# Moving the second expert's choice, the ranks and the slots within a round of neighbourhood attention

### Which function is being tuned?

```python
h = tok_ref(x, W, b, gamma, beta)                       # (32, 252, 128)
h = h + attn_ref(layernorm(h), qkv_w, qkv_b, rpb, proj_w, proj_b)
...
# ffn_ref, on layernorm(h)
logits = xf @ Wg + bg
probs = jax.nn.softmax(logits, axis=-1)
_, top_idx = jax.lax.top_k(probs, 2)
mask = jnp.any(top_idx[:, :, None] == jnp.arange(8)[None, None, :], axis=1)
comb = probs * mask
for e in range(8):
    out = out + comb[:, e:e + 1] * (gelu(xf @ W1[e] + b1[e]) @ W2[e] + b2[e])
```

### What does the change do?

The first choice stays at the end of the round. The second choice moves into the next round, between the weighings of the first four groups. The ranks stand behind the whole spread and ahead of the scores, in one piece and in bank 5 in place of bank 3, so they wait for the weighing of the seventh group, which has read that bank. The slot operations follow the first half of the products (0 and 1), the softmax's subtraction (2) and the second half of the products (3 to 5). No operation is added or left out.

```diff
@@ scores(n)
-                wait(pe, s_slot, SLS * (sum(cs[-1] <= n - 3 for cs in GATED) - 1) + 1)
@@ spread(c, between)
                 for g in range(NG):
                     wait(pe, s_pv, NG * c + g - 1)
+                    if g == 0:
+                        wait(pe, s_slot, SLS * (sum(cs[-1] <= c - 3 for cs in GATED) - 1) + 1)
@@ PE
-            def ranks(i, first):
+            def ranks(i, c):
...
+                pe.wait_ge(s_g, GS * i + GS)
+                wait(pe, s_slot, SLS * i)
+                pe.wait_ge(s_pv, min(NG * c + NG - 1, NG * NC))
+                r = bank[5][0:TT, RANKS:RANKS + n * NE].rearrange("p (t e) -> p t e", t=n)
+                nc.tensor.matmul(r, before[:, :], chosen[:, 0:n, :], start=True, stop=False)
+                for t in range(1, n):
                     nc.tensor.matmul(r[:, t:n, :], ones16[:, :], chosen[:, 0:n - t, :], start=False, stop=False)
...
             def attention(c, par, inside):
...
-                    if g in (2, 3) and c - 2 in ENDS_WITH:
-                        ranks(ENDS_WITH[c - 2], g == 2)
...
+                if c - 2 in ENDS_WITH:
+                    ranks(ENDS_WITH[c - 2], c)
                 if inside(1):
                     scores(c + 1)
@@ DVE
             def attention(c, par, inside):
-                def slots_between(g):
-                    if c - 2 in ENDS_WITH and 4 <= g:
-                        for i in ((0,), (1,), (2, 3), (4, 5))[g - 4]:
-                            slot_step(ENDS_WITH[c - 2], i)
+                picked = ENDS_WITH.get(c - 2)
+                gated = ENDS_WITH.get(c - 1)
+
+                def second_picks(g):
+                    if picked is not None and g < 4:
+                        for i in ((1,), (2,), (3, 4), (5, 6))[g]:
+                            gate_pick(picked, 1, i)
 
                 if inside(0):
-                    weigh(c, par, slots_between)
+                    weigh(c, par, second_picks)
...
                 if inside(2):
                     products(c + 2, par, 0)
+                if picked is not None:
+                    slot_step(picked, 0)
+                    slot_step(picked, 1)
                 if inside(1):
                     softmax_less_max(c + 1)
+                if picked is not None:
+                    slot_step(picked, 2)
                 if inside(2):
                     products(c + 2, par, 1)
-                gated = ENDS_WITH.get(c - 1)
+                if picked is not None:
+                    for i in range(3, SLS):
+                        slot_step(picked, i)
...
                 if gated is not None:
-                    gate_pick_all(gated, 0)
+                    first_picks(gated)
                 if inside(1):
                     softmax_lower(c + 1)
-                if gated is not None:
-                    gate_pick_all(gated, 1)
                 if inside(0):
                     residual_shift(c)
```

More of the change, by code:

```diff
@@ L834, in gate_logits @@
                 ins.then_inc(s_lg, 1)
-            def ranks(i, first):
+            def ranks(i, c):
                 n = tiles_of(i)
[L839 to L845, removed]
+                pe.wait_ge(s_g, GS * i + GS)
[4 more added lines that the diff above has]
+                for t in range(1, n):
                     nc.tensor.matmul(r[:, t:n, :], ones16[:, :], chosen[:, 0:n - t, :], start=False, stop=False)
-                if not first:
-                    nc.tensor.matmul(r, ones16[:, :], view(counted, TT, 0, [0, n], [1, NE]), start=False, stop=True
-                                     ).then_inc(s_rank, 1)
+                nc.tensor.matmul(r, ones16[:, :], view(counted, TT, 0, [0, n], [1, NE]), start=False, stop=True
+                                 ).then_inc(s_rank, 1)
             def attention(c, par, inside):
@@ L1451, in gate_pick, with first_picks @@
                 ins.then_inc(s_pr if (j, i) == (0, 6) else s_hot if (j, i) == (1, 5) else s_g, 1)
-            def gate_pick_all(group, j):
+            def first_picks(group):
                 for i in range(1, 7):
-                    gate_pick(group, j, i)
+                    gate_pick(group, 0, i)
             def slot_step(group, i):
@@ L1462, in slot_step @@
                     V.tensor_tensor(slot[:, 0:n, :],
-                                    bank[3][0:TT, RANKS:RANKS + n * NE].rearrange("p (t e) -> p t e", t=n),
+                                    bank[5][0:TT, RANKS:RANKS + n * NE].rearrange("p (t e) -> p t e", t=n),
                                     view(region, TT, 0, [0, n], [1, NE]), ALU.add).then_inc(s_slot, 1)
@@ L1486, in attention @@
             def attention(c, par, inside):
-                def slots_between(g):
-                    if c - 2 in ENDS_WITH and 4 <= g:
-                        for i in ((0,), (1,), (2, 3), (4, 5))[g - 4]:
-                            slot_step(ENDS_WITH[c - 2], i)
+                picked = ENDS_WITH.get(c - 2)
[4 more added lines that the diff above has]
+                            gate_pick(picked, 1, i)
                 if inside(0):
-                    weigh(c, par, slots_between)
-                elif c - 2 in ENDS_WITH:
-                    for i in range(6):
-                        slot_step(ENDS_WITH[c - 2], i)
+                    weigh(c, par, second_picks)
+                else:
+                    for g in range(4):
+                        second_picks(g)
                 if inside(2):
                     products(c + 2, par, 0)
+                if picked is not None:
+                    slot_step(picked, 0)
+                    slot_step(picked, 1)
                 if inside(1):
                     softmax_less_max(c + 1)
+                if picked is not None:
+                    slot_step(picked, 2)
                 if inside(2):
                     products(c + 2, par, 1)
-                gated = ENDS_WITH.get(c - 1)
+                if picked is not None:
+                    for i in range(3, SLS):
+                        slot_step(picked, i)
                 if inside(-1):
```

### What does the profiler show before the change?

One profiled execution on the slowest core, in us unless ns is written; L12 is line 12 of the kernel. 1 busy time (PEld: TensorE's weight loads), 2 busy tenths in 40 slices (PEclk: granted clock), 3 DMA queues, 4 the chain that ended last, 5 costly groups with the idle time before them and its releaser, 6 DMA issues.

```text
span 830.2 us, 17245 instructions
## 1 busy us (share of the span) xinstructions
PE 633.5 (76%) x5057; PEld 417.5 (50%) x5058; DVE 635.9 (77%) x1284; ACT 414.7 (50%) x924; POOL 539.1 (65%) x520
## 2 busy tenths in 40 slices
PE   7965568889888889888889873049999999999000
PEld 3543125546535555445555443027877878787000
DVE  4657578898988988988899784238888888888265
ACT  3467435434555344555432333037777777777243
POOL 6468514556967878886887877716777777777200
PEclk9987579999989999998999997569999999999655
DMA  6444100000000000000000151522333333331597
GB/s 188 130 137 152 52 0 1 1 1 3 25 26 27 24 14 17 26 27 26 20 17 17 48 217 39 129 72 80 94 89 87 86 90 93 81 91 36 130 263 205
DMA packets 79301, 59.43 MB, mean 72 GB/s; under 512 B 8638, under 2 KB 73767, under 8 KB 78736
## 3 DMA queue, kind: packets, MB, share of 16 engines
q1 hardware_dynamic: 66800, 41.15, 17.7%
q0 software_dynamic: 10848, 16.81, 6.9%
q10 hardware_dynamic: 1600, 0.81, 0.4%
HBM read 31.80 MB, written 28.30 MB: 72 GB/s over the span
## 4 chain that ended last, share of the span: by engine, by line
PE 45%; DVE 22%; issue 11%; POOL 7%; ACT 7%; SPq 5%; DMA 3%; DVEq 0%; POOLq 0%; ACTq 0%
DVE qk L1326 8%; PE banks L800 5%; DVE chan L1365 5%; PE banks L801 5%; POOL slots L635 4%; PE banks L784 3%; PE banks L917 3%; PE banks L933 3%; PE banks L931 3%; PE banks L918 3%; PE banks L919 3%; PE banks L935 3%; PE banks L755 2%; POOL results L677 2%; SPq L528 2%
## 5 line engine op out<-in xcount | busy, mean ns | idle before, releaser
L647 POOL TENSOR_TENSOR chan<-chan 128x504 f32<-128x504 f32 (+1 forms) x96 | 153.4, 1618 | 83.2 <-DVE chan L1365 80.6
L677 POOL DMA_INDIRECT results<-pool_mem,ids x147 | 154.6, 1052 | 77.2 <-issue 47.0
L1365 DVE TENSOR_TENSOR chan<-banks,v 128x819 f32<-128x819 f32 x128 | 125.9, 1007 | 34.5 <-PE banks L801 32.0
L800 PE MATMUL banks<-p_hi,head_expand 128*128 128x504 f16 (+1 forms) x256 | 96.9, 379 | 55.1 <-issue 47.4
L635 POOL DMA_INDIRECT slots<-xrow,idx x96 | 95.3, 992 | 29.3 <-issue 25.6
L1186 ACT ACTIVATE chan<-banks,cols 128x384 f32<-128x384 f32 x196 | 103.8, 581 | 18.7 <-PE banks L919 7.9
L1589 DVE SCALAR_TENSOR_TENSOR chan<-chan 128x384 f16<-128x384 f32 x196 | 105.2, 557 | 4.5 <-ACT chan L1193 1.0
L1326 DVE TENSOR_TENSOR qk<-banks,k 128x2772 f32<-128x2772 f32 x32 | 97.0, 3035 | 8.1 <-ACT q_copy L1089 8.1
L931 PE MATMUL banks<-qk,chan 128*128 x588 | 102.5, 219 | 0.9 <-DVE chan L1589 0.8
L933 PE MATMUL banks<-qk,chan 128*128 x588 | 102.2, 219 | 0.0
L935 PE MATMUL banks<-qk,chan 128*128 x588 | 102.0, 219 | 0.0
(11 more groups left out here) (217 smaller groups left out, 1418.9 us busy)
## 6 DMA issues: line engine op xcount, KB each, us to landing
pool_mem<-slots SPq DMA_DIRECT2D x49, 198.0 KB
qk<-results SPq DMA_DIRECT2D x32, 252.0 KB
pool_mem<-in_L_ffn_W_dram SPq DMA_DIRECT2D x16, 256.0 KB, 3.0
w_halves<-pool_mem SPq DMA_DIRECT2D x32, 128.0 KB, 2.1
out_dram<-tokens SPq DMA_DIRECT2D x16, 252.0 KB
qk<-in_x_dram SPq DMA_DIRECT2D x15, 256.0 KB, 3.2
qk<-w_halves SPq DMA_DIRECT2D x1, 3072.0 KB, 11.7
results<-pool_mem,ids POOLq DMA_INDIRECT x147
```

The source lines that it names most:

```text
L647: G.tensor_tensor(into, into, more, ALU.add).then_inc(s_add, 1)
L677: pool.indirect_dma_start(out=results, out_offset=bass.IndirectOffsetOnAxis(ap=ids[(u - 2) % 4][:, k:k + 1], axis=0), in_=ys[u % 2][:, k, ...
L800: nc.tensor.matmul(dst, lhsT, p_hi[:, j0:j0 + nj, :], start=True, stop=False)
L1365: V.tensor_tensor(view(pv, C, SUB * g, [CT, KS], [1, SUB]), by_key(4 + 2 * (g % 2)), view(v[par], C, LP * b + SUB * t, [1, KS], [1, SUB]), ...
```

### How long did it take before?

| | value |
|---|---|
| time, median of 3 (lowest, highest) | 832.72 us (831.55, 835.12) |
| the profiled execution, its own time | 831.94 us |
| its span | 830.2 us |
| mean granted clock of PE | 0.881 |
| DVE busy, whole span | 635.9 us (77%) |
| PE busy, whole span | 633.5 us (76%) |
| POOL busy, whole span | 539.1 us (65%) |
| DVE busy in 329 to 353 us, a round that ends in the slots of a pair | 23.12 of 24.00 us |
| DVE busy in 353 to 377 us, the round after | 21.57 of 24.00 us |
| PE busy in 329 to 353 us | 20.04 of 24.00 us |
| POOL busy in 329 to 353 us | 19.71 of 24.00 us |

### Faster or slower?

Slower: a run takes 3.3% more time than it did.

The changed kernel takes 858.91 us (median; 858.01 to 863.16) against 832.13 us before: the ratio is 1.0326, with a 95% interval of 1.0282 to 1.037. That is 26.8 us more, in a kernel that does the same operations. The profiled execution took 858.01 us, its span is 856.3 us, and the mean granted clock of PE is 0.875 (0.881 before).

What follows compares the result with a forecast made beforehand. The prediction took DVE to set the pace, busy for 23.12 us of 24.00. An added 1.0 to 1.3 us a pair over seven pairs, 7 to 9 us, led to 839.5 us, with a range of 834.5 to 844.

Steps and rivals of the forecast that it cites:

- The second choice costs nothing where it stood: At its old place, its 1.5 us were said to cost nothing, as the third weighing still waits 0.16 us for PE.
- Operations 3 to 6 cost 0.9 to 1.0 us, at 0.23 to 0.26 us each: Second choice's last four operations, behind the third weighing on DVE: said to add 0.9 to 1.0 us.
- The products start at about the same time: With the slots gone from the weighings, DVE's products were to start at about the same 348.1 us.
- The slots come on top with 1.3 us, and the ranks push the scores so that the maximum waits 0.1 us more: Six slot operations add an estimated 1.3 us; ranks push the scores to about 347.6, adding 0.1 us or so of wait.
- 1.0 to 1.3 us a pair, 7 to 9 us in all: The forecast's sum of added time: 1.0 to 1.3 us for each of seven pairs, 7 to 9 us.
- POOL's idle time takes up the later slots: Slots reach POOL some 2 us after its sends started; its idle time should take that up.
- A part is given back where PE's clock is lower: Where PE's clock is lower and the spread waits longer, part of the sum may be given back; no size stated.

### Why was the prediction wrong?

The main cause of the 26.8 us is one small operation of DVE that waits for POOL. `chosen`, the sum of the two choices over 126x64 numbers, has both operands in SBUF. In its new place it starts 0.08 to 0.09 us after POOL's first addition over 128x1008 numbers and lasts until that addition is over: 2.31 us where it took 0.23, in seven rounds. With the second choice moved one weighing earlier, so that this operation comes ahead of the addition, and nothing else changed, the kernel took 836.95 us in place of 858.91. That is 22.0 us of the 26.8. Of the rest, 2.8 us are the new places of the slots and ranks (835.54 us with these moved alone, by its ratio), and the remainder, 1 to 2 us, the second choice among the weighings. In the other direction, three maxima and one such sum were added to the kernel before in each of the seven rounds, so that the sum started 0.21 us behind POOL's addition: it took 2.18 us each time and the kernel 849.77 us. With a maximum over one operand in the sum's place the kernel took 829.91 us.

Seven stalls of 2.08 us are 14.6 us. The rest of the 22.0 us comes with the stall. In one round, compared because PE's clock fell at the same point in it in both kernels, PE waits 2.41 us for the held weighing, its granted clock over the stretch from the third weighing to the products is 0.84 in place of 1.00 (the lower of its two levels, 1.2 GHz, for a part of it), and DVE's last two weighings wait 0.23 and 0.59 us for it. In the kernel with the operation moved ahead, the clock in that stretch is 1.00 and those waits are gone; the stretch is 2.93 us shorter, of which 2.08 are the stall itself. In the seven rounds it is shorter by 2.9 to 3.4 us each, with the clock at 1.00 in each where it is 0.82 to 0.84 in each in the changed kernel: 22.1 us in all, in the one profiled execution of either. `hit`, another operation with two operands in SBUF, is held too, 0.67 us in the changed kernel and 0.33 us in the other, but in the compared round this costs nothing by itself: behind it DVE waits for PE's scores all the same (0.51 us, and 0.27 in the other).

The Trainium skill states the rule in "SBUF — State Buffer", section "Who interferes with whom": a VectorE instruction with two inputs in SBUF contends with a GpSimd instruction that reads SBUF, and which of them waits is settled by the order of issue. The trace agrees: held for 2.08 us when it started 0.08 us behind the addition, not held when it started 0.05 us ahead. That POOL waited in its stead shows as 0.04 us at most, though the sum had another 0.17 us to run: its addition took 2.36 us there and 2.32 with a maximum in the sum's place.

Step by step:

- "The second choice costs nothing where it stood" was right: in the compared rounds the third weighing starts 6.17 us after DVE starts on the lower half of the probabilities both before and after. In rounds at the full clock in the kernel before it starts after 4.49 us with the second choice and after 4.47 us without.
- "Operations 3 to 6 cost 0.9 to 1.0 us, at 0.23 to 0.26 us each" is the step that failed. It priced each operation by its time in its old place, where POOL was sending rows. In the new place POOL adds, and the last of the four cost 2.31 us. Operations 3 to 5 took 0.21 to 0.22 us, nearly as priced.
- "The products start at about the same time" failed with it: they started 2.33 us later. With the collision gone they start 0.60 us earlier than before. The slots that left the weighings gave back more than was reckoned: six weighings were put at 6.3 us, twice the 3.17 us of three, and took 5.89 us with nothing between them, in the kernel with the slots and ranks moved alone, where the stretch with the slots took 7.06 us.
- "The slots come on top with 1.3 us, and the ranks push the scores so that the maximum waits 0.1 us more": the mechanism was right. From the products to the next lower half the compared round grew by 1.43 us without the collision. The wait for the scores was 0.27 us there, and 0.46 us with the slots and ranks moved alone.
- "1.0 to 1.3 us a pair, 7 to 9 us in all" does not follow from its terms: with products that start at the same time, 1.3 us for the slots and 0.1 us for the wait make 1.4 us a pair, some 10 us. Without the collision the compared round is 0.84 us longer than before, and the whole kernel 1.0050 of before (1.0027 to 1.0074), some 4 us. The kernel without the collision has three operations of the choice behind the third weighing and not four; three lengthen the stretch from 5.89 to 6.46 us, 0.19 us each, so that with four 1.03 us a pair are an estimate. That the stated sum comes near this is partly luck: what it leaves out of its own terms stands against the 0.4 us by which the six weighings were put too long.
- "POOL's idle time takes up the later slots" was not tested by itself; with the slots moved and no collision the whole cost was 2.8 us, so it leaves little room for more.
- "A part is given back where PE's clock is lower" did not hold in the rounds of a pair: the stall made new stretches at the lower clock there, 0.82 to 0.84 in place of 1.00. The five rounds between took 3.3 us less in all than before, as three of them no longer began at the lower clock; they did so without the collision too.

The direction was right, and without the collision the time, 836.95 us, would have lain in the stated range; the term that decides was not in the sum. A hint stood in the trace of the kernel before: in its seven rounds `hit` took 0.45 to 0.55 us and ended 0.15 us after the first of POOL's additions, and `counted`, over 126x8 numbers, took 0.34 to 0.36 us and ended 0.02 us after the third. In its new place `counted` took 0.15 us in the compared round. In one round of the kernel before, on DVE and on POOL:

```profile
347.82 0.35 DVE L1479 TENSOR_TENSOR counted<-counted,fresh 126x8 f16<-126x8 f16 x1
```
```profile
343.21 9.80 POOL L647 TENSOR_TENSOR chan<-chan 128x1008 f32<-128x1008 f32 x6 [1.69 <-DVE chan L1365]
```

### What carries over to other kernels?

The price of a small DVE operation belongs to its place as much as to its size. Before moving one, list its operands: with both in SBUF, look at what POOL runs at the new place, and above all at what DVE itself has just released there. Put it ahead of that release, or at a place where POOL issues no tensor operation (beside POOL's sends of rows it took 0.23 us here); where DVE paces PE, such a stall can cost the clock of what follows too, as it did in all seven rounds here.

### What did the runs show that was not expected?

- A held operation shows no idle time. It is counted as busy, 2.31 us for 126x64 numbers. The way to find it is to compare the duration of one form between two kernels (0.23 us before, 2.31 after) or between rounds: `hit`, over 126x128 numbers, took 0.67 to 0.69 us in six rounds of the changed kernel and 2.38 us in the seventh, where it started 0.09 us behind an addition. What a hold costs depends on where in POOL's operation it begins.
- The margin is about a tenth of a microsecond. The sum that started 0.05 us ahead of POOL's addition was free (830.39 us); started 0.08 us behind it, the sum was held for 2.08 us, and a kernel in which it started 0.21 us behind took 17 us more than before (849.77 us).
- The weighings, DVE operations with one operand in PSUM and one in SBUF, keep their 0.99 to 1.01 us beside the same additions of POOL.
- A maximum over one SBUF operand isn't held either (0.21 us, 0.21 us behind the addition). The Trainium skill says in "SBUF — State Buffer", section "Who interferes with whom", that on this chip `tensor_reduce` never contends; the trace agrees. It does not follow that every operation with one operand in SBUF is safe: ahead of the rounds of the kernel before, a DVE copy of 32x2 numbers that started 0.15 us behind a POOL operation over 128x512 numbers took 1.02 us and ended 0.02 us after it, where copies of 32x1 took 0.14 us. No run here tests that.
